# A two-layer cross-attention and expert kernel: pipelined query stage, one attention stream in layer 0, weights split ahead of their stage

## The edit

- Query stage: statistics, scales, transposes and splits go group by group (four batches), with two groups of input buffers; a group's work is issued between the products of the group before. The weight comes in four pieces, its low part made by VectorE instead of GpSimd. The high part of the result is written by ScalarE (a second activation) instead of a VectorE copy. In the later groups the stage also loads and splits attention's first key and value weights and, in layer 0, its first context.
- Attention: layer 0's two passes are one stream of 32 batches; the second pass's weights are loaded and split around batch 15. The prologue has no weight or context work left. In the last four heads of the last batch, the output weight is split into the buffers of the key and value weights.
- Output stage: uses that weight; residual rows come in four parts, and the first attended batches are loaded first.
- Layer 1's FFN gathers two experts ahead (four buffers) and turns the next expert's rows earlier. In layer 0's FFN the low part of W2 moves from GpSimd to VectorE.
- All hardware loops of the touched stages are unrolled.

```diff
 def query_stage(...)
+                for b in range(CG):
+                    turn(b)
+                for g in range(NG):
+                    pe.wait_ge(xt_lo_done, CG * (g + 1))
                     for t in range(T):
...
+                        if g == 0:
+                            pe.wait_ge(w_lo_done, t // TP + 1)
+                        product(nc, qp[n % 4][:], [...]).then_inc(q_done, 1)
+                        if t in AFTER and g + 1 < NG:
+                            turn((g + 1) * CG + AFTER[t])
 # VectorE of the query stage
+                group_stats(0)
+                weight_low(0)
...
+                for g in range(NG):
                     for t in range(T):
...
+                        if n < 2:
+                            weight_low(2 + n)
+                        if t == 0 and g + 1 < NG:
+                            group_stats(g + 1)
+                        if t in AFTER and g + 1 < NG:
+                            split_low((g + 1) * CG + AFTER[t])
+                        if g in (1, NG - 1) and t < DC:
+                            first_weights((0 if g == 1 else DC) + t)
+                        if split_here and g == 2 and t < DC:
+                            nc.vector.tensor_tensor(c_lo[:, 0, t], c_raw[:, t], f32(c_hi[:, 0, t]), ALU.subtract)
 def attention_pass(...)
+    ALL = NB * len(passes)
...
+            if k == 0 and new_weights(b):
+                split = [("weights",)]
+            if last and k >= NH - 4:
+                split = [("out_weights", k - NH + 4)]
...
 # TensorE of attention
+                            if new_weights(b) and u == V(0):
+                                pe.wait_ge(w_lo_done, end)
+                            if new_weights(b) and u == K(0, 0, 1):
+                                pe.wait_ge(w_lo_done, 2 * DC)
...
-                pe.wait_ge(w_hi_done, 1)
-                pe.wait_ge(w_lo_done, 1)
...
 def output_stage(...)
-                    dve.wait_ge(w_hi_done, 1)
-                    nc.vector.tensor_tensor(w_lo[:], w_raw[:], f32(w_hi[:]), ALU.subtract).then_inc(w_lo_done, 1)
...
 def ffn_stage_turned(...)
-                def w2_low(n, par):
-                    for c in range(FQ):
-                        pool.wait_ge(w2_hi_d, n * FQ + c + 1)
-                        nc.gpsimd.tensor_tensor(w2_lo[:, par, c], w2_raw[:, par, c], f32(w2_hi[:, par, c]),
-                                                ALU.subtract).then_inc(w2_lo_d, 1)
...
+                def w_low(n, par, c):
                     dve.wait_ge(w1_hi_d, n * FQ + c + 1)
                     nc.vector.tensor_tensor(w1_lo[:, par, c], w1_raw[:, par, c], f32(w1_hi[:, par, c]),
                                             ALU.subtract).then_inc(w1_lo_d, 1)
+                    dve.wait_ge(w2_hi_d, n * FQ + c + 1)
+                    nc.vector.tensor_tensor(w2_lo[:, par, c], w2_raw[:, par, c], f32(w2_hi[:, par, c]),
+                                            ALU.subtract).then_inc(w2_lo_d, 1)
```

More of the change, by code:

```diff
@@ L165, in query_stage @@
     NG = NB // CG
+    PIECES = 4
+    TP = T // PIECES
+    weights, raw, c_raw, c_hi, c_lo = shared
+    wk_hi, wk_lo, wv_hi, wv_lo = (weights[:, i] for i in range(4))
+    AFTER = {T - CG + b: b for b in range(CG)} if T > CG else {b: b for b in range(CG)}
     with ExitStack() as ctx:
         st = Stage(nc, ctx, tag)
[L168 to L172, removed]
+        x_own = [st.sb(f"x{i}", [NQ, CG, D], F32) for i in range(2)]
+        x_of = [x_own[g % 2][:] for g in range(NG)]
+        stats, moments = st.sb("stats", [NQ, NB, 6], F32), st.sb("moments", [NQ, NB, 2], F32)
+        veps, std, rstd, newton = (st.sb(n, [NQ, NB], F32) for n in ("veps", "std", "rstd", "newton"))
+        xt_hi = st.sb("xt_hi", [P, 2, DC, CG * NQ], F32R)
+        xt_lo = st.sb("xt_lo", [P, 2, DC, CG * NQ], F32R)
         w_raw = st.sb("w_raw", [P, DC, T * P], F32)
@@ L202, in _ @@
                         sp.dma_start(queries[:, bass.ds(g * CG, CG), t], f32(q_out[:, t % 2])).then_inc(q_stored[t % 2], 16)
+                        if t == 0 and g + 2 < NG:
+                            sp.wait_ge(xt_done, CG * (g + 1))
+                            load_x(g + 2)
+                        if n == T + DC:
+                            sp.wait_ge(kv_lo_done, DC)
+                            sp.dma_start(raw[:, :].rearrange("p (c n) -> p c n", c=DC),
+                                         first_pass[2].rearrange("(c p) n -> p c n", p=P)).then_inc(raw_in[1], 16)
@@ L224, in _ @@
[L224 to L231, removed]
+                    at = (slice(None), b // CG % 2, slice(None), slice(b % CG * NQ, (b % CG + 1) * NQ))
@@ L251, in _, with weight_high, root, split_high @@
-                for b in range(NB):
+                def weight_high(p):
+                    act.wait_ge(w_in[p], 16)
+                    nc.scalar.activation(w_hi[:, :, piece(p)], w_raw[:, :, piece(p)], ACT.Copy).then_inc(w_hi_done, 1)
+                def root(g):
+                    act.wait_ge(var_ready, g + 1)
+                    of = slice(g * CG, (g + 1) * CG)
+                    nc.scalar.activation(std[:, of], veps[:, of], ACT.Sqrt).then_inc(std_ready, 1)
+                def split_high(b):
@@ L255, in _ @@
+                root(0)
+                weight_high(0)
+                for b in range(CG):
+                    split_high(b)
+                weight_high(1)
                 act.wait_ge(bias_done, 1)
-                with act.Fori(0, NG) as g:
+                for g in range(NG):
                     for t in range(T):
@@ L269, in _, with turn @@
             def _(pe):
-                for b in range(NB):
+                def turn(b):
                     pe.wait_ge(xn_ready, b + 1)
-                    if b >= 2:
-                        pe.wait_ge(xt_lo_done, b - 1)
+                    if b >= 4:
+                        pe.wait_ge(xt_lo_done, b - 3)
                     for c in range(DC):
-                        last = nc.tensor.transpose(xp[b % 2][:, c, 0:NQ], x_all[:, b, c * P:(c + 1) * P],
+                        last = nc.tensor.transpose(xp[b % 4][:, c, 0:NQ], x_of[b // CG][:, b % CG, c * P:(c + 1) * P],
@@ L288, in _ @@
                             ((w_hi[:, c, t * P:(t + 1) * P], w_lo[:, c, t * P:(t + 1) * P]),
-                             (xt_hi[:, c, cols], xt_lo[:, c, cols])) for c in range(DC)]).then_inc(q_done, 1)
+                             (xt_hi[:, g % 2, c], xt_lo[:, g % 2, c])) for c in range(DC)]).then_inc(q_done, 1)
+                        if t in AFTER and g + 1 < NG:
+                            turn((g + 1) * CG + AFTER[t])
 def assign_banks(plan, banks):
@@ L364, in attention_pass @@
         st = Stage(nc, ctx, tag)
[L365 to L368, removed]
+        weights, w_raw, c_raw, c_hi, c_lo = shared
+        wk_hi, wk_lo, wv_hi, wv_lo = (weights[:, i].rearrange("p (c n) -> p c n", c=DC) for i in range(4))
+        wv_raw = w_raw[:, :].rearrange("p (c n) -> p c n", c=DC)
+        wk_raw = c_raw[:, :, :].rearrange("p c k -> p (c k)")[:, 0:DC * TW].rearrange("p (c n) -> p c n", c=DC) if split_here else None
+        c_flat = c_raw[:, :, :].rearrange("p c k -> p (c k)") if split_here else None
+        wo_hi = weights[:, 0:2].rearrange("p a n -> p (a n)")[:, 0:TO * D]
+        wo_lo = weights[:, 2:4].rearrange("p a n -> p (a n)")[:, 0:TO * D]
         kx = st.sb("kx", [P, 2 * TT, KPAD], F32R)
@@ L417, in group, with parts_here, wo_piece, new_weights @@
             return b * NG + g
+        def parts_here(b):
+            return 32 * len(range(FIRST_KEPT + (b - FIRST_KEPT) % 2, b + 1, 2))
+        def wo_piece(n):
+            half, at = divmod(n * PIECE, DC * TW)
+            cols = slice(n * PIECE, (n + 1) * PIECE)
+            return (w_raw, c_flat)[half][:, at:at + PIECE], wo_hi[:, cols], wo_lo[:, cols]
+        def new_weights(b):
+            return (b + 1) % NB == 0 and b + 1 < ALL
         def cut(parts):
@@ L498, in batches @@
         def batches(program):
-            for b in range(NB):
-                program(b, b % 2, b == NB - 1, b // 2)
+            for b in range(ALL):
+                program(b, b % 2, b == ALL - 1, b // 2)
         with nc.Block() as block:
@@ L593, in _ @@
                 if split_here:
-                    wait_first(pool, ctx_in, 32, passed)
+                    wait_first(pool, ctx_in, 16, passed)
                     for c in range(DC):
                         nc.gpsimd.tensor_copy(c_hi[:, 1, c], c_raw[:, c]).then_inc(ctx_hi_done, 1)
-                        pool.wait_ge(ctx_hi_done, DC + c + 1)
+                        pool.wait_ge(ctx_hi_done, c + 1)
                         nc.gpsimd.tensor_tensor(c_lo[:, 1, c], c_raw[:, c], f32(c_hi[:, 1, c]), ALU.subtract).then_inc(ctx_split, 1)
+                for n in range(2):
+                    pool.wait_ge(wo_hi_done, n + 1)
+                    raw, high, low = wo_piece(n)
+                    nc.gpsimd.tensor_tensor(low, raw, f32(high), ALU.subtract).then_inc(wo_lo_done, 1)
```

(82 more changed lines are left out.)

376 lines of the change are left out of this document (196 added, 180 removed).

## What the kernel has to compute

```python
x = x + xattn0(layernorm(x), ctx)   # inner 1024, 16 heads of 64
x = x + ffn0(layernorm(x))          # 8 experts, FF 2048, each takes its top 400 rows, gelu
x = x + xattn1(layernorm(x), ctx)   # inner 512, 16 heads of 32
x = x + ffn1(layernorm(x))          # 8 experts, FF 512, each row goes to its best expert, at most 200, relu

def xattn(x, ctx):
    q, k, v = heads(x @ Wq + bq), heads(ctx @ Wk + bk), heads(ctx @ Wv + bv)
    return merge(softmax(q k^T * scale) v) @ Wo + bo
def ffn(x):                          # per expert, on gathered rows
    return scatter_add(gate * (act(x[rows] @ W1 + b1) @ W2 + b2))
```

## The kernel as it stood

| | |
|---|---|
| time, median of 3 runs (lowest to highest) | 4282.99 us (4279.65 to 4283.15) |
| profiled execution: time / span | 4288.38 us / 4286.6 us |
| TensorE matmul busy | 3723.5 us, 87% of the span |
| VectorE / ScalarE / GpSimd busy | 59% / 47% / 10% |
| DMA, mean over the span | 109 GB/s |
| mean granted TensorE clock | 0.922 of full |

### Its profile

The page is one execution under the profiler, slowest core; times in us unless marked ns, Lnnn a source line. Parts: engine busy times, 40 slices in busy tenths (PEclk is TensorE's granted clock), DMA queues, the critical chain, the costliest instruction groups (busy, mean ns, idle before and its releaser), DMA issues. The chain is left out here.

```text
span 4286.6 us, 60489 instructions
## 1 busy us (share of the span) xinstructions
PE 3723.5 (87%) x22074; PEld 3420.5 (80%) x22074; DVE 2509.1 (59%) x4887; ACT 1996.8 (47%) x3942; POOL 418.8 (10%) x341
## 2 busy tenths in 40 slices
PE   5799999987999999764699899569999999997557
PEld 4799999986999999643699899559999999996345
DVE  4477767763666666536433333246777777775555
ACT  2355555543555555311344444225666656653133
POOL 0000000000000000020234333200000000000225
PEclk9899999987999999786799999879999999996768
DMA  3644444424334333132344433343233233220344
GB/s 112 206 132 140 159 148 137 136 68 139 108 107 131 113 109 109 49 95 73 116 129 122 125 114 114 76 147 95 66 98 95 66 98 95 66 70 19 105 148 120
DMA packets 272635, 466.90 MB, mean 109 GB/s; under 512 B 49220, under 2 KB 181444, under 8 KB 260076
## 3 DMA queue, kind: packets, MB, share of 16 engines
q1 hardware_dynamic: 259308, 443.43, 33.5%
q0 software_dynamic: 13056, 19.86, 2.3%
HBM read 290.35 MB, written 101.76 MB: 91 GB/s over the span
## 5 line engine op out<-in xcount | busy, mean ns | idle before, releaser
L734 ACT ACTIVATE a_work<-a_sc,a_neg_max 100x722 f32<-100x722 f32 x497 | 429.1, 863 | 659.5 <-DVE a_neg_max L814 659.5
L68 PE MATMUL a_up<-a_wv_hi,a_c_lo 128*121 128x512 f32 x1152 | 475.8, 413 | 78.1 <-DVE a_wv_lo L774 78.1
L68 PE MATMUL a_up<-a_c_hi,a_wk_lo 128*128 128x362 f32 (+1 forms) x1536 | 523.1, 341 | 0.0
L68 PE MATMUL a_up<-a_c_lo,a_wk_hi 128*128 128x362 f32 (+1 forms) x1536 | 504.3, 328 | 0.0
L68 PE MATMUL a_up<-a_c_hi,a_wk_hi 128*128 128x362 f32 (+1 forms) x1536 | 503.4, 328 | 0.0
L814 DVE TENSOR_REDUCE a_neg_max<-a_sc 100x1 f32<-100x722 f32 x497 | 449.4, 904 | 47.8 <-PE a_sc L659 47.3
L68 PE MATMUL a_up<-a_wv_lo,a_c_hi 128*121 128x512 f32 x1152 | 456.3, 396 | 0.0
L68 PE MATMUL a_up<-a_wv_hi,a_c_hi 128*121 128x512 f32 x1152 | 455.7, 396 | 0.0
L821 DVE TENSOR_TENSOR a_pt<-a_tp,a_pt 121x600 fp32r<-121x600 f32 x512 | 397.9, 777 | 91.0 <-ACT a_pt L740 82.2
L718 ACT ACTIVATE a_kx<-a_up,a_bk 128x362 fp32r<-128x362 f32 (+1 forms) x768 | 387.4, 561 | 127.4 <-PE a_up L68 127.1
L667 PE MATMUL a_tp<-ident,a_work 100*121 100x100 f32 x3072 | 420.1, 274 | 15.4 <-DVE a_work L806 15.4
(11 more groups left out here) (279 smaller groups left out, 7522.0 us busy)
## 6 DMA issues: line engine op xcount, KB each, us to landing
f_w_raw<-in_L_w SPq DMA_DIRECT2D x80, 1024.0 KB
a_c_hi<-ctx_parts SPq DMA_DIRECT2D x32, 1452.0 KB, 6.9
a_c_lo<-ctx_parts SPq DMA_DIRECT2D x32, 1452.0 KB, 11.4
a_q_in<-queries SPq DMA_DIRECT2D x512, 50.0 KB, 2.2
a_c_raw<-in_ctx_t SPq DMA_DIRECT2D x16, 1452.0 KB, 6.6
ctx_parts<-a_c_hi SPq DMA_DIRECT2D x16, 1452.0 KB, 4.9
ctx_parts<-a_c_lo SPq DMA_DIRECT2D x16, 1452.0 KB, 8.8
a_kx<-a_k_low SPq DMA_DIRECT2D x256, 90.5 KB, 2.2
```

What stands on the lines that cost most here:

```text
L68: last = nc.tensor.matmul(out, w, m, start=(first and n == 0), stop=(final and n == len(todo) - 1))
L734: nc.scalar.activation(probs[:, k % 2, 0:NK].rearrange("p (a n) -> p a n", a=2), scores_at(k, last)[0:NQ, :, 0:KH], ACT.Exp, bias=neg_max[ ...
```

## On the chip

Run time went down by 4.3%.

The changed kernel takes 4099.93 us (median of 4 runs, 4094.06 to 4103.0) against 4283.07 us before (4279.65 to 4287.44): a ratio of 0.957, 95% interval 0.9554 to 0.9587, 183 us less. Its profiled execution took 4094.06 us with a span of 4092.3 us; the span before was 4286.6.

What follows compares the result with a forecast made beforehand. The prediction took TensorE to bound the kernel, busy 3723.5 of 4286.6 us. Its terms summed to 240 us, 5 of it lost again in the tail: 4283 - 235 = 4048 us, range 3990 to 4115.

Steps and rivals of the forecast that it cites:

- Query stage: Query stages of both layers: heads of 20 to 25 us, transposes hidden between products, 20 us new waits; gain about 55 us.
- Attention: Attention: split-weight waits (78.1 us) almost vanish, about 8 us come back, joined passes fill the drain (some 25 us); gain 95.
- the 5 us of tail: Attention's tail: splitting the output weight there loses 5 us of the summed gain again.
- Output: Output stages: waits of 43.3 and 42.6 us shrink to about 10 each, only attended rows left to load; gain 65 us.
- FFN: FFN: 29.9 us of low-weight waits mostly go as GpSimd frees raw buffers, gathers two ahead give a few; gain 25.
- The way that the forecast gave for a slower kernel: Layer 0's FFN: VectorE's both low parts delay 128 hidden blocks by 2 us each, 256 us lost, about 4305 us; slower 0.03.

## Afterwards

### Why the prediction was right in direction and too high in gain

The forecast was 4048 us (3990 to 4115); measured were 4099.93. The main cause of the measured outcome is the one it named: TensorE bounds the kernel, and long waits at the heads of stages were taken off it. By the traces its idle time fell from 563 to 398 us, which is 165 of the 194 us between the two profiled executions; the same 22074 matmuls took 29 us less, at a mean granted clock of 0.940 instead of 0.922. Three steps make most of it: attention with its preloaded weights and layer 0's two passes joined into one stream (75 us by stages), the output weight split in attention's tail (56), and the FFN of layer 0, where the low part of W2 moved from GpSimd to VectorE (44). With the two passes parted again the kernel took 4150.02 us, 46 us of the gain lost; with W2's low part alone back on GpSimd it took 4133.82 us, 30 lost. The preloading of the first weights and of the output weight was not undone by itself; its 19 and 21, 34 and 32 us are the shortening of four stage heads in the trace.

By terms, forecast against trace (235 against 194 us):

- **Query stage, 55 against 15 us: the term that failed.** The step was that with groups of four batches the heads shrink to 20 to 25 us, that transposes hide between products, and that VectorE has room in layer 0, so that 20 us of new waits, in layer 1, are all that is lost. The heads came out as forecast in sum: 15.2 us in layer 0 (42.5 before) and 27.9 in layer 1 (50.0 before), 49 us less together. The waits behind them were mis-sized: they grew from 9.1 to 25.0 us in layer 0, where nothing was put down, and from 9.1 to 27.9 in layer 1, 35 us in all. And the transposes brought nothing: heads of 20 to 25 us less 20 us of waits make 23 to 33 of the 55 us, so the rest must have been the transposes' time, but they are TensorE's own work, and it was busy for 140 us of the two stages before and after. The waits come from two queues. The split of the next group's rows stands in ScalarE's queue behind results, each of which waits for the store from two results before; and the statistics hold VectorE for 6 us and, through the root, ScalarE for about 4 us behind the first result of each group. With four result buffers instead of two and nothing else changed, layer 0's products took 86.8 us instead of 107, and the kernel 4079.09 us. In layer 1, with four products in a group, the buffers changed nothing; with the statistics started one result earlier the stage was 7 us shorter there and 6 in layer 0 (4085.26 us). The share of VectorE's busy time (29.62 of 76 us), from which the forecast took its room, said nothing of this: what counted was the order of two queues.
- **Attention, 95 less the 5 us of tail against 75 us.** The weights' waits went as forecast (25.3 and 27.1 us before the first product became 6.1 and 5.8), and so did the wait and the drain between the passes: attention 0 became 44 us shorter. What was missed is a new wait in each prologue. The long wait for weights had hidden the context's load and the queries' loads, and without it TensorE waits for a buffer whose emptying is queued behind them, 6.8 us in layer 0 and 10.6 us in layer 1, whose attention became 9.4 us longer. With the context of layer 1 loaded earlier its wait was 5.6 us; what makes the rest was not tried.
- **Output, 65 against 56 us.** The heads shrank as forecast, by 65 us, to 9.4 and 7.8 us, but layer 1's stage became 10.5 us longer behind its head. In its first 45 us GpSimd waits 32.2 us for the residual rows and VectorE then 10.3 us for GpSimd; their load also used to run under the wait for the weight. This is read from the trace and was not tried.
- **FFN, 25 against 48 us: too low, and for another reason.** The forecast said that slow GpSimd held the raw weight buffers. With W2's low part left on VectorE and GpSimd making as many remainders that nobody used, the kernel took 4148.26 us, 49 us of the gain gone, though no weight buffer waited for GpSimd: VectorE's operations were held while GpSimd worked. About 10 us of the gain stayed when W2's move alone was undone; the unrolled loops, what else was changed there, were not measured by themselves. In layer 1, where GpSimd still makes W2's low part, the gain of the earlier gathers (31.0 to 18.9 us of waits) was taken back by TensorE's waits for hidden low parts, up from 7.9 to 21.7 us.

That the time fell inside the range was in part luck: the other three terms were 64 us too high together, and the FFN's, for a reason that the runs contradict, 23 us too low. With an FFN that gained the 25 us of the forecast, the kernel would have taken some 4123 us, above the range (an estimate: 4099.93 and 23).

The way that the forecast gave for a slower kernel, VectorE too slow with both low parts, did not come: its three remainders per hidden block take 0.58 and twice 0.69 us, and TensorE's waits in front of the first product fell to 4.4 us.

### What to carry to other kernels

A long wait at the head of a stage hides whatever else runs under it. Before counting it as gain, list the loads that are issued under it and ask what will wait for them once it is gone: here layer 1's attention and output stages became 20 us longer behind their heads, with waits for key moves and residual rows in them. When stages are turned into a pipeline, don't compare busy shares; follow one item through the in-order queues of every engine and look for a wait (a store, a root) that stands in front of the next item's work. And joining two passes can be worth more than the wait between them: here it was worth 46 us against a wait of 25, since the drain and the matmuls at a low clock behind the wait go too.

### What the runs showed of the hardware

- A VectorE remainder of two SBUF operands stood still while GpSimd ran one of its own, and not for one operation but for all four in a row: 5.18 us instead of 0.58 beside 4.94 us of GpSimd work on unrelated buffers. The Trainium skill (SBUF — State Buffer, section "SBUF: two separate sides") says that VectorE, on an operation with two SBUF inputs, and a GpSimd operation that reads SBUF share one pair of ports under an exclusive lock, held for a whole instruction, and that the loser blocks. The traces agree with that; that the loser did not get in between four GpSimd operations (their recorded spans overlap by 0.05 us) is what these runs add. An operation of VectorE that reads its rows from PSUM, `f_y_val`, kept its time: with GpSimd's unused remainders 28 of its 32 had such work beside them, and their mean (the ns behind the comma, first line) is that of the changed kernel, where none had (second line):

```profile
L1906 DVE TENSOR_SCALAR f_y_val<-f_xp,f_xg 100x512 f32<-100x512 f32 x32 | 22.6, 746 | 12.1 <-PE f_xp L1939 10.9
...
L1892 DVE TENSOR_SCALAR f_y_val<-f_xp,f_xg 100x512 f32<-100x512 f32 x32 | 22.6, 746 | 12.1 <-PE f_xp L1925 11.0
```

- A wait of TensorE cost more than its length: in layer 0's query stage four result buffers instead of two took 16.1 us off the waits (24.7 to 8.6) and 20.2 us off the stage, and the granted clock over its products rose from 0.89 to 0.96. Behind the 7.27 us wait matmuls started 0.33 us apart instead of 0.18, and the granted clock of the stretch (last line, third number from the end) was 0.50 of full, the lower of its two levels:

```profile
40.40 0.34 PE L68 MATMUL q_qp<-q_xt_hi,q_w_lo 128*128 128x400 f32 x1
40.58 0.35 PE L68 MATMUL q_qp<-q_xt_lo,q_w_hi 128*128 128x400 f32 x1
...
49.22 0.54 PE L68 MATMUL q_qp<-q_xt_lo,q_w_hi 128*128 128x400 f32 x1
49.55 0.54 PE L68 MATMUL q_qp<-q_xt_hi,q_w_hi 128*128 128x400 f32 x1
...
48.70:52.00 3.30, 3.28 (x10) 3.25 (x11) 0.00 (x0) 0.00 (x0) 0.00 (x0) 0.50 0.38 124
```
